# SyncE's transfers in a new order, products of zeros in TensorE's opening, and evictions released by freed slots, in a four-layer graph network

## What was changed

- SyncE's list is written anew. The park and the turn of a tile are now separate steps, and parks of later tiles stand ahead of turns of earlier ones. The load of `W1r` (`loads[1]`) moves from behind `swap` to behind the store of count block 6, `swap` moves from L0's aggregation to L1B's products, and the turns of L2's weights are interleaved with L1B's last tiles. Turned counts, features and weights get semaphores of their own.
- VectorE makes its squares for the next convolution in other iterations (`SQUARED_AT`), and those of the weights earlier.
- TensorE gets 4, 1 and 6 products of zeros (512 columns each) in the opening, and the 64-column product of zeros that closed each of the 20 counting stretches goes. ScalarE's `counts_of` waits for `hot_used`, the slots that the last counting products free, in place of `counts_ready`.
- GpSimd's general path (counts too large for one part) waits for the turned counts once and then by tile.

```diff
--- before.py
+++ after.py
@@ -285,9 +285,14 @@
 
     BY_COUNTING = 6
 
+    SQUARED_AT = {L0: [(), (), (0,), (1,), (), (), (2,), (3,), (4,), (5,)], L1A: [(i,) for i in range(NT)],
+                  L1B: [(), (), (), (0,), (1,), (2,), (3,), (4,), (5,), ()]}
+
     def wait_turned_counts(engine, blocks=NT):
 
-        engine.wait_ge(cT_loaded, 64 * blocks)
+        for k in range(2):
+            if blocks > k:
+                engine.wait_ge(cT_loaded[k], 64 * ((blocks + 1 - k) // 2))
 
     def squares_of(dram, m):
 
...
@@ -431,41 +440,68 @@
             rows += [(VSLOT[s], CONVS[s]["bias"], s - 2) for s in (L1B, L2, L3A, L3B)]
             loads = [("w", n) for n in range(2, len(weights))]
             order = [("f", 0), ("f", 1), ("f", 2), ("v", rows[0]), ("v", rows[1])]
-            turns = {s: [("h", (s, i)) for i in range(NT)] for s in (L1A, L1B, L2)}
-            order += [("t", b) for b in range(BY_COUNTING)] + loads[:1] + [("t", b) for b in range(BY_COUNTING, NT)]
-            order += [("v", rows[2]), ("s", None)] + loads[1:2]
-            order += turns[L1A][:2] + loads[2:3] + [("v", rows[5])] + turns[L1A][2:]
-            order += loads[3:4] + turns[L1B][:2] + [("v", rows[6])] + loads[4:5] + turns[L1B][2:]
-            turned_weights = [("h", (None, j)) for j in range(2 * KF)]
-            order += turned_weights[:KF] + loads[5:6] + turned_weights[KF:] + turns[L2][:2] + loads[6:7] + turns[L2][2:]
+
+            def parks(s, *tiles):
+                return [("park", (s, i)) for i in tiles]
+
+            def turns(s, *tiles):
+                return [("turn", (s, i)) for i in tiles]
+
+            def tail(s):
+                return [step for i in range(6, NT) for step in turns(s, i - 2) + parks(s, i)] + turns(s, 8, 9)
+
+            W = None
+            order += [step for b in range(BY_COUNTING) for step in (("tp", b), ("tr", b))] + loads[:1]
+            order += [("tp", 6)] + loads[1:2] + [("tr", 6), ("tp", 7), ("tr", 7), ("tp", 8)] + parks(L1A, 0)
+            order += [("tr", 8), ("tp", 9)] + parks(L1A, 1) + [("tr", 9)] + turns(L1A, 0, 1) + [("v", rows[2])]
+            order += loads[2:3] + [("v", rows[5])]
+            order += parks(L1A, 2) + turns(L1A, 2) + parks(L1A, 3) + turns(L1A, 3) + parks(L1A, 4, 5) + tail(L1A)
+            order += loads[3:4] + parks(L1B, 0, 1) + turns(L1B, 0, 1) + [("v", rows[6])] + parks(L1B, 2, 3, 4, 5)
+            order += loads[4:5] + turns(L1B, 2) + parks(L1B, 6) + turns(L1B, 3) + parks(L1B, 7, 8, 9) + [("s", None)]
+            order += turns(L1B, 4) + parks(W, 0) + turns(L1B, 5) + parks(W, 1) + turns(W, 0) + turns(L1B, 6) + parks(W, 2)
+            order += turns(W, 1) + turns(L1B, 7) + parks(W, 3) + turns(W, 2) + turns(L1B, 8) + turns(W, 3) + turns(L1B, 9)
+            order += loads[5:6] + parks(W, 4, 5) + turns(W, 4) + parks(W, 6) + turns(W, 5) + parks(W, 7) + turns(W, 6)
+            order += parks(L2, 0) + turns(W, 7) + parks(L2, 1) + turns(L2, 0, 1) + parks(L2, 2, 3) + loads[6:7]
+            order += turns(L2, 2) + parks(L2, 4) + turns(L2, 3) + parks(L2, 5) + tail(L2)
             order += [("v", rows[3]), ("v", rows[4]), ("v", rows[7]), ("v", rows[8])] + loads[7:]
             for kind, what in order:
-                if kind == "t":
+                if kind == "tp":
 
                     sp.wait_ge(counts_squared, what + 1)
                     sp.dma_start(count_rows[what], count_squares[what >= BY_COUNTING][:, :]).then_inc(counts_parked, 16)
+                elif kind == "tr":
+
                     sp.wait_ge(counts_parked, 16 * (what + 2))
+                    if what > 1:
+                        sp.wait_ge(cT_loaded[what % 2], 64 * (what // 2))
                     for m in range(4):
                         sp.dma_start(countT16[32 * m:32 * m + 32, 2 * what:2 * what + 2, :, :].rearrange(
                             "p h (c q) d -> p (h c) (q d)", q=2).rearrange("p c (g i) -> p c g i", i=32),
-                            squares_of(count_rows[what], m)).then_inc(cT_loaded, 16)
-                elif kind == "h":
+                            squares_of(count_rows[what], m)).then_inc(cT_loaded[what % 2], 16)
+                elif kind == "park":
+
+                    s, i = what
+                    n = nth(s, i) if s is not None else nth_weight(i)
+                    sp.wait_ge(squared, n)
+                    sp.dma_start(rows_dram[n - 1], squares[:, (n - 1) % 2, :]).then_inc(parked[(n - 1) % 2], 16)
+                elif kind == "turn":
 
                     s, i = what
                     n = nth(s, i) if s is not None else nth_weight(i)
                     r = (n - 1) % 2
-                    sp.wait_ge(squared, n)
-                    sp.dma_start(rows_dram[n - 1], squares[:, r, :]).then_inc(parked[r], 16)
                     if n == 1:
                         sp.wait_ge(counts_out, NW + 2)
                     wait_parked(sp, n)
                     if s is not None:
                         sp.wait_ge(lo_done, tile(s, i - 2))
+                    elif i > 1:
+                        wait_turned_weight(sp, i - 2)
                     for m in range(4):
                         to = zT[32 * m:32 * m + 32, r, :, :] if s is not None else \
                             wstage[32 * m:32 * m + 32, i % KF, :].rearrange("p (k n) -> p k n", n=P)
                         sp.dma_start(to.rearrange("p k (g i) -> p k g i", i=32),
-                                     squares_of(rows_dram[n - 1], m)).then_inc(turned_in[r], 16)
+                                     squares_of(rows_dram[n - 1], m)).then_inc(
+                                         (turned_in if s is not None else weight_in)[r], 16)
                 elif kind == "s":
 
                     sp.wait_ge(counts_squared, NT)
...
@@ -629,7 +663,13 @@
                         general_columns(NT - 1)
                         add_beta(NT - 1)
                     else:
-                        with pool.Fori(0, NT) as i:
+                        if s == L0:
+                            wait_turned_counts(pool, BY_COUNTING)
+                        with pool.Fori(0, BY_COUNTING) as i:
+                            general_columns(i)
+                        for i in range(BY_COUNTING, NT):
+                            if s == L0:
+                                wait_turned_counts(pool, i + 1)
                             general_columns(i)
                 with pool.Else():
                     if s == L2:
@@ -710,12 +750,16 @@
                     wait_loaded(act, n)
                     for c in range(KF):
                         if s == L2:
-                            wait_turned(act, nth_weight(KF * slot + c), c % 2)
+                            wait_turned_weight(act, KF * slot + c)
                         nc.scalar.copy(part_of(w_hi, s, slot, c), staged_part(s, c)).then_inc(whi_done, 1)
 
+            visited = [act.alloc_register(f"act_visited{h}") for h in range(2)]
+            for h in range(2):
+                act.reg_mov(visited[h], 0)
+
             def counts_of(b, h):
 
-                act.wait_ge(counts_ready, 2 * b + h + 1)
+                act.wait_ge(hot_used[h], act.snap(visited[h], min_val=RING, max_val=NW * (ETP + RING)) + RING)
                 nc.scalar.activation(count16[:, bass.ds(b, 1), h * NS:(h + 1) * NS].rearrange("p o (a n) -> p (o a) n", a=2),
                                      ps[:, COUNT + 2 * h:COUNT + 2 * h + 2, 0:NS // 2], ACT.Copy,
                                      accum_out=deg_win[:, bass.ds(b, 1), h]).then_inc(counts_out, 1)
...
@@ -1349,10 +1389,11 @@
                         products(s, i, i % 2)
                         if i < NT - 2:
                             lo(s, i + 2, i % 2)
-                        if i < NT - 4:
-                            square(s, i + 4, i % 2)
-                        elif s == L1B:
-                            square_weight(i - (NT - 4))
+                        if i < 4:
+                            if s == L1B:
+                                square_weight(i)
+                            else:
+                                square(s, i + 6, i % 2)
 
                 def combine(i, r):
 
@@ -1525,13 +1566,11 @@
                         combine(i, i % 2)
                         if s == L0 and i < NT - BY_COUNTING:
                             square_counts(BY_COUNTING + i)
-                        if s == L1B and i in (2, 3):
-                            square_weight(KF + 2 * i - 4)
-                            square_weight(KF + 2 * i - 3)
-                        if i in (2 + late, 3 + late):
-                            square(s + 1, i - 2 - late, i % 2)
-                        if i in (6, 7):
-                            square(s + 1, i - 4, i % 2)
+                        if s == L1B and i in (1, 2):
+                            square_weight(KF + 2 * i - 2)
+                            square_weight(KF + 2 * i - 1)
+                        for k in SQUARED_AT[s][i]:
```

(33 more changed lines are left out.)

## What the kernel has to compute

```python
h = relu(layernorm(x)); agg = segment_sum(h[src], dst) / max(deg_in, 1)
x = x + relu(agg @ W_l.T + b_l + h @ W_r.T)                                  # L0
h = relu(layernorm(x))
h = relu(mean_in(h) @ W1l + b1 + h @ W1r)                                    # L1A
x = x + mean_in(h) @ W2l + b2 + h @ W2r                                      # L1B
h = relu(layernorm(x)); n = mean_out(h[dst] @ W_neigh.T + b_neigh)           # L2, sums by src
o = h + relu(h @ W_self.T + b_self + n)
x = x + layernorm(o) * gamma + beta
h = relu(layernorm(x))                                                       # L3A, L3B
x = x + gcn(relu(gcn(h, W1, b1)), W2, b2)       # gcn: self loops, weights 1/sqrt(deg deg)
```

## Where the time went without the edit

| what | before |
|---|---|
| time, median of 3 runs (lowest to highest) | 694.64 us (693.9 to 694.92) |
| time of the profiled execution | 693.28 us |
| its span | 691.5 us |
| TensorE busy | 631.2 us (91%), granted clock 0.97 on average |
| VectorE busy / ScalarE busy | 401.4 us (58%) / 303.9 us (44%) |
| TensorE's counting products (L1646) | 420 of 320 columns, 65.5 us busy, 7.4 us idle ahead of them |
| `count_rows` stores, `rows` stores, issue to landing | 2.2 us, 2.4 us |

### One profiled run, no edit

How to read it: one execution, slowest core, us unless ns; L and a number is a source line. 1 busy time by engine, 2 the same in 40 slices (tenths; PEclk the granted TensorE clock), 3 DMA queues, 4 the chain that set the end, 5 groups by cost and what they waited for, 6 DMA issues and landing times.

```text
span 691.5 us, 11104 instructions
## 1 busy us (share of the span) xinstructions
PE 631.2 (91%) x3047; PEld 512.7 (74%) x3048; DVE 401.4 (58%) x875; ACT 303.9 (44%) x628; POOL 85.3 (12%) x135
## 2 busy tenths in 40 slices
PE   6889999999108999999999896999999999999997
PEld 4556677778106888888888775888888898889886
DVE  6989989858108653333355476865599942350312
ACT  5968766642004345432123223222458864464320
POOL 4433432100000000000000000000135243000000
PEclk9999999999658999999999998999999999999999
DMA  6200425215785342124244424544210000000102
GB/s 226 84 1 21 55 41 76 40 62 95 142 196 139 68 95 64 61 68 120 56 95 97 100 78 102 138 95 101 63 61 2 0 2 1 0 1 1 46 16 90
DMA packets 151842, 48.38 MB, mean 70 GB/s; under 512 B 133500, under 2 KB 137396, under 8 KB 151800
## 3 DMA queue, kind: packets, MB, share of 16 engines
q1 hardware_dynamic: 150520, 45.34, 28.2%
q10 hardware_dynamic: 1280, 2.56, 1.0%
HBM read 30.44 MB, written 17.44 MB: 69 GB/s over the span
## 4 chain that ended last, share of the span: by engine, by line
PE 76%; DMA 8%; DVE 6%; SPq 4%; issue 3%; ACT 1%; POOL 0%; DVEq 0%; ACTq 0%; POOLq 0%
PE ps L1667 30%; PE ps L1760 18%; PE ps L1797 12%; PE ps L1823 8%; PE ps L1646 7%; DMA rows<-squares 2%; SPq L467 2%; SPq L449 2%; DMA wstage<-in_L_gnn_W1r 2%; DMA count_rows<-count_squares 2%; DMA swap<-count 1%; DVE src_hot L1159 1%; DVE stats L1131 1%; DVE own L1380 1%; DMA wstage<-rows 1%
## 5 line engine op out<-in xcount | busy, mean ns | idle before, releaser
L1760 PE MATMUL ps<-p_hi,cstage 128*128 128x512 f32 x400 | 158.8, 397 | 43.0 <-DVE own L1380 37.6
L1760 PE MATMUL ps<-p_lo,cstage 128*128 128x512 f32 x400 | 157.8, 394 | 0.0
L1667 PE MATMUL ps<-w_hi,hT_hi 128*128 128x512 f32 x320 | 126.2, 395 | 0.6 <-issue 0.4
L1667 PE MATMUL ps<-w_hi,hT_lo 128*128 128x512 f32 x320 | 124.6, 390 | 0.0
L1667 PE MATMUL ps<-w_lo,hT_hi 128*128 128x512 f32 x320 | 124.6, 389 | 0.0
L1760 PEld LDWEIGHTS ps<-p_hi,cstage 128*128 128x128 f32 x400 | 76.6, 191 | 61.7 <-DVE own L1380 39.5
L1760 PEld LDWEIGHTS ps<-p_lo,cstage 128*128 128x128 f32 x400 | 76.5, 191 | 15.9
L1646 PE MATMUL ps<-src_hot,dst_hot 128*128 128x320 bf16 x420 | 65.5, 300 | 7.4 <-DVE src_hot L1159 4.3
L1159 DVE TENSOR_SCALAR src_hot<-iota,nodeT 128x640 bf16<-128x640 f16 x210 | 68.6, 384 | 5.5 <-PE ps L1646 3.5
L1667 PEld LDWEIGHTS ps<-w_hi,hT_hi 128*128 128x128 f32 x320 | 60.1, 188 | 13.4 <-issue 0.9
L1667 PEld LDWEIGHTS ps<-w_hi,hT_lo 128*128 128x128 f32 x320 | 60.1, 188 | 12.6
(11 more groups left out here) (156 smaller groups left out, 963.3 us busy)
## 6 DMA issues: line engine op xcount, KB each, us to landing
rows<-squares SPq DMA_DIRECT2D x38, 256.0 KB, 2.4
zT<-rows SPq DMA_DIRECT2D x120, 64.0 KB, 2.5
count_rows<-count_squares SPq DMA_DIRECT2D x10, 320.0 KB, 2.2
countT<-count_rows SPq DMA_DIRECT2D x40, 80.0 KB, 3.2
x<-in_x ACTq DMA_DIRECT2D x1, 2304.0 KB
out_x<-x SPq DMA_DIRECT2D x9, 256.0 KB
wstage<-rows SPq DMA_DIRECT2D x32, 64.0 KB, 2.4
wstage<-in_L_gnn_W SPq DMA_DIRECT2D x2, 1024.0 KB, 5.6
```

The lines of the kernel that those rows point to most:

```text
L1667: last = nc.tensor.matmul(ps[:, bank, :], a[:, r, k, :], w[:, slot, k, :], start=n == 0, stop=n == len(pairs) - 1)
L1760: last = nc.tensor.matmul(ps[:, AGG + r, :], cstage[:, part, k, :], p_[:, k, :], start=n == 1, stop=n == 2 * len(parts) * NT)
```

## Expected

TensorE was taken to bound the kernel, except at two places where it waits for VectorE, which waits for a transfer far down SyncE's list. Terms: 694.6 - 24 - 8 - 2 + 1 = 662 us; predicted 661.5, range 650 to 672 us.

## Timing with the edit

Change in run time: -5.3%.

The changed kernel takes 657.8 us (median of 4 runs, 656.73 to 658.39) against 694.43 us before (693.9 to 694.92). The ratio is 0.9471, with a 95% interval of 0.9454 to 0.9487: 5.3% faster, 36.6 us. The profiled executions have spans of 655.9 and 691.5 us, 35.6 us apart.

A forecast was written before the change was run, and what follows sets the result against it.

The forecast's parts named there:

- The load of `W1r` held VectorE, and so TensorE, in L0's aggregation: L0's aggregation: VectorE's weight split waits 34.3 us for `W1r`; issuing the load at about 160 us brings it near 176, not 208.
- Behind it stands the next transfer that VectorE needs, the turned tile 0 of L1A: L0's aggregation, VectorE at i == 5: tile 0, behind block 9's turn, is turned near 197 us, so not all 31 us return.
- 24 us in L0's aggregation: Gain in L0's aggregation: it ends near 206 us instead of 229.9, with 6 to 9 us estimated for the load ahead.
- 8 us in L1B's stage, less 1 us for `swap`: L1B: turning L2's weights earlier gives 8 us in the aggregation; `swap` inside the products and parks may cost 1 us.
- 2 us from the closing products in 20 counting stretches: Counting: dropping the product that closes each of 20 stretches saves perhaps 2 us.
- The zeros of the opening fill holes only: Opening: the added products of zeros fill holes, the clock being nowhere low there; no term in the sum.
- The way to the other side: the new order starves the products of L1A or L1B: SyncE held about 9 us by `swap` and loads; three stages lose over 33 us, giving 698 us; slower by over 0.2%: 0.03.

## Looking back

### Why the prediction was right

The main cause of the 36.6 us is the order of SyncE's list, together with the earlier making of VectorE's squares (the 32x32 transposes that SyncE then parks) where parks were put ahead. To park is to store such a tile to DRAM, and to turn it is to read it back in four pieces; `swap` exchanges halves of the count matrix by way of DRAM. In two stages TensorE waited for work that needed a transfer far down that list: 34.3 us in L0's aggregation (for `W1r` and what stood behind it) and 8.6 us in L1B's (for the turned weights of L2). The first wait is now 4.0 us long and the second is gone. L0's aggregation takes 53.7 us in place of 81.7, and L1B's products and aggregation 104.2 in place of 111.9. Of the spans' difference of 35.6 us these two stages make 35.7.

- **The load of `W1r` held VectorE, and so TensorE, in L0's aggregation.** Right. The split of the weights on VectorE, predicted for 176 us, ran at 177.5 us with no wait before it.
- **Behind it stands the next transfer that VectorE needs, the turned tile 0 of L1A.** Right, and it is what limits the gain. With the load moved alone (`swap` left in its place), the aggregation fell only from 81.7 to 77.3 us and the kernel took 690.98 us (0.9965 of before): a wait of 24.5 us for tile 0 took the place of the one for the load. With `swap` moved alone, which stood ahead of both, it fell to 66.9 us, and with both moved to 61.5. The parks that stand ahead, the load behind a store and not ahead of one, and the other iterations for squares together bring it to 53.7. What each of these gives was not separated; 1.9 of these 7.8 us are the clock of the last 40 products (11.46 us at a granted clock of 0.80, then 9.54 at 1.00).
- **24 us in L0's aggregation.** It was 28.0. The term that was mis-sized is the delay of the count blocks by the load in the same queue: I took 6 to 9 us, and the last block's store came 2.4 us later than before (178.79 against 176.38 us). From the turn of the last block to that of tile 0 I took 7 us; it was 5, since tile 0 had been parked before. So tile 0 was turned at 190.25 us, not near 197. From there to the end of the aggregation I took 9 us and it was 11.7, which hid a part of both errors: the end came at 201.94, not 206. Where the load stood ahead of a store that SyncE waits for, that store took 6.29 us; in the changed kernel it stands in front of four reads, whose issue grew to 5.10 us from 3.45.
- **8 us in L1B's stage, less 1 us for `swap`.** The net was 7.7, and that it lies so near 7 is luck, as both terms were too small: the aggregation fell by 12.2 us (57.5 to 45.3), and the products grew by 4.5 (54.4 to 58.9; 2.6 to 4.5 in the traces of the changed kernel and of its variants), 2.6 of them one wait and the rest products at a lower granted clock, 0.95 in the 34.5 us behind. With the load and `swap` moved and the rest of the old order kept, the stage took 118.8 us, 6.9 more than before: 2.5 in the products and 4.4 in the aggregation, since `swap` pushes back a list in which each step of park, wait and turn takes 5.1 us. With the parks also put one step ahead, and VectorE's squares in the old iterations, most of the wait only moved: the aggregation took 50.6 us and not 61.9, but the products 64.6 and not 56.9, because the parks then waited for squares and tiles came every 6.8 us. The stage took 115.2 us. The other 11 us, to 104.2, came only with the new list and the new iterations of the squares together; the squares alone were not run.
- **2 us from the closing products in 20 counting stretches.** This step failed as far as the two kernels show it: L0's aggregation began at 148.19 us before and at 148.25 after. With the closing products put back into the changed kernel the time was 1.4 us longer, 657.93 against 656.53 us (both with a mask on a loaded length added), with intervals that overlap, and the aggregation began 2.0 us later. So these products may have a price of that size when the mask is there, and without it no saving showed. Neither the times nor the traces, one of each kernel, settle which of the two holds, and why the opening differs by 1 to 2 us between kernels stays open.
- **The zeros of the opening fill holes only.** Right as to time: without them the kernel took 655.84 us, with them 656.53 (both with that mask). The reason given, that the clock is nowhere low in the opening, is what the granted clock of 1.00 says there; yet 16 transposes took 428 ns each without the zeros and 279 with them. Counting did not begin later for it (13.62 and 13.54 us).
- **The way to the other side: the new order starves the products of L1A or L1B.** It came in small: L1A's stage kept its 99.7 us, and L1B's products lost the 4.5 us named above, where that case needed more than 33 us.
- **The range.** 657.8 us lies in 650 to 672, below the 661.5 of the likeliest case. With the measured terms the sum is 694.6 - 28.0 - 7.7 = 658.9 us: L0's 4 us more weigh heavier than the 2 us of counting that did not come.

Part of the first gain is the clock. Before, TensorE did nothing from 177 to 208 us, the granted clock of that stretch was 0.53 (the 1.2 GHz level, against 2.4), and the 80 products behind it took 19.9 us; 80 at full clock take 18.1 (200 took 45.35), so 1.8 us of the stage were the clock. After, 15.4 us with 10.8 of them busy show a granted clock of 0.89 and the last 40 products run at 1.00. The Trainium skill, "TensorE: Matmul & The Clock Gate", section "What's actually happening", says that the throttled state is the default and that activity releases it; the traces agree.

### What to carry to other kernels

Where one in-order engine issues all transfers, read which entry of its list ends each long wait, and then which entry would end the next one: in L0's aggregation moving the load that ended the longest wait gave 4.4 us, moving the exchange (`swap`) that stood before both gave 14.8, and moving the two gave 20.2. Count also what the moved transfer costs in its new place: `swap` took back 6.9 us in L1B's stage as long as the rest of the list was the old one. A bounce through DRAM costs a full landing time per step if store and reads stand together in the list; the store of the next piece ahead of the reads of this one hid it (5.1 to 3.4 us a step), but it shortened the whole stage by no more than 3.6 us until the engine that fills the store's buffer worked as far ahead as the list did. A large transfer that can stand anywhere has a price that depends on its neighbours, so place it where the next store in the list is not waited for at once.

### What the runs showed of the hardware that was not expected

- A load of 1 MB in the same queue delayed what followed very differently by position: a store of 320 KB directly behind it landed after 6.29 us in place of 2.9, while ahead of four reads it stretched their issue from 3.45 to 5.10 us and moved the last store by 2.4 us.
- While `swap`'s way back (two transfers of 800 KB) is under way, reads issued behind it take longer to issue: the four issued at 314.60 us in the changed kernel took 6.21 us and the park behind them 2.08, where 2.6 and 0.6 are usual. A single park right behind the way back, in the kernel with both moves, was issued in its usual 0.63 us (at 319.93), but SyncE could go on to its reads only at 329.14. The changed kernel:

```profile
313.24 1.26 SPq L514 DMA_DIRECT2D count<-swap  x2
314.60 6.21 SPq L502 DMA_DIRECT2D zT<-rows  x4
320.86 2.08 SPq L486 DMA_DIRECT2D rows<-squares  x1
```

- With one register operation more for each counting stretch (the mask) the aggregation began 0.7 to 1.7 us later in the four kernels made from the one before, and 0.2 us earlier in the changed one. That the operation is the cause is not shown, as there is one trace of each kernel.
- Products of zeros in the opening shortened the 16 transposes of `wstage` from 428 to 279 ns each, while the granted clock of that stretch reads 1.00 with them and without.
